# Nine of 49 destination tiles of a graph convolution summed edge by edge, and what moves with it

## The chip, the cores and the metric

The kernel runs on one core of a Trainium2 chip. The metric is the device time of one execution in microseconds. Before the change it is 2289.46 us, the median of three runs (2287.98 to 2290.44).

## The reference

There are 6250 nodes with 256 features and 206250 edges, sorted by destination. The edges contain one loop per node, and the convolution adds one more.

```
def conv(z, W, b):                     # row, col: source and destination of an edge
    h = z @ W
    msg = h[row] * (dis[row] * dis[col])[:, None]       # dis = 1/sqrt(degree)
    return segment_sum(msg, col, n) + b
z = batchnorm(relu(conv(layernorm(x), W0, b0)))
z = batchnorm(relu(conv(z, W1, b1)))
x = x + z
x = x + moe_block(layernorm(x))        # 16 experts, two per token, layernorm behind it
```

## The kernel before

Nodes are padded to 49 tiles of 128. Both convolutions are done as dense products: for each destination tile `t` there is a matrix of edge counts, 49 blocks of 128 x 128 (how many edges go from source `s` of block `h` to destination `d`), and the tile's sum is 49 matmuls of a count block with the 128 x 512 block `h` of `m.h`. The 512 columns are the 256 features in two parts, a rounded high part and the rest (lines 366 and 370). The two halves of the sum are added later.

The stages run one behind the other, with a barrier of all engines between them:

- Edge stage (line 101): packs source and destination of each edge into one word, stores the words to DRAM (`m.codes`), finds where each pair of destinations starts, fetches the edges by indirect DMAs from GpSimd (lines 197 and 202), and leaves `keyT` and `loT`: for each destination pair, up to 126 edges by high and low part of the source. It works in 7 windows of 8 tiles. It also counts the edges and sets the flags `GOOD` and `BAD`; under `BAD` a much slower general path runs.
- Input stage (line 391): 25 batches of two tiles. SyncE loads `x`, VectorE takes statistics (lines 451 and 463), ScalarE the root (493), GpSimd normalises both tiles (430), TensorE transposes (476) and multiplies by W0 (484), ScalarE and VectorE write the two parts of `m.h`.
- Build stage (line 588): for step `t`, in eight places `q`, VectorE makes the one-hots of 8 destination pairs (lines 630 and 636), TensorE multiplies them to counts (674), and in the same place six or seven matmuls of the product of tile `t - 1` follow (683). ScalarE copies the counts out of PSUM (706); ScalarE and VectorE convert them to bytes (714 and 656), and SyncE stores these, 784 KB per tile (731), for the second convolution. The tail of tile `t - 2` (scale, add, transpose, relu, statistics, store; lines 531 to 585) is spread over the places: the add in place 1, the transpose in 3, the relu in 4, the statistics in 5. GpSimd fills a DRAM buffer with zeros (742). Steps 4 to 47 are a hardware loop of two steps.
- Norm and project (lines 968 and 996): batch norm, product with W1, new `m.h`; 49 tiles are loaded one by one.
- Product stage (line 1073): the second convolution. The bytes are loaded again (1112), widened by VectorE and ScalarE (1100 and 1102), and 49 matmuls per tile follow (1166), in a hardware loop for most steps.
- Gate, route, expert and combine stages: the MoE block, which the change does not touch. The expert stage is written out without a hardware loop and mixes matmuls with indirect DMAs of GpSimd.

The order of the work inside a stage is the order in which each engine's instructions are written. `wait(engine, sem, n)` and `wait_ge` hold the engine, and everything behind it on this engine, until the count is reached.

Of the kernel before, what the change touches and what calls it, by code (L numbers as in the profile page):

```python
# [33 lines left out]
P = 128  # L34
# [15 lines left out]
WT = 7  # L50
# [8 lines left out]
GOOD, BAD = 0, 1  # L59
MT = -(-(2 * N + (P - 1) * NE) // P)  # L60
# [32 lines left out]
def edge_stage(nc, m, src, dst, columns):  # L93
    ROW = 4 * P
    SHIFT = CODE - 7
    with ExitStack() as ctx:
# [27 lines left out]
        sums, bad = sb("sums", [P, 2], F32), sb("bad", [P, 1], F32)  # L124
# [10 lines left out]
        s_degrees = sem("window_degrees_ready")  # L135
# [5 lines left out]
        def load(engine, to, vector, s_pads_set, s_in):  # L141
            for first, end in pieces:
                if first == 96:
                    engine.wait_ge(s_pads_set, 1)
                engine.dma_start(to[first:end, :], vector[first * CH:end * CH].rearrange("(p c) -> p c", c=CH)).then_inc(s_in, 16)
            engine.dma_start(to[full:full + 1, 0:E - full * CH], vector[full * CH:E].rearrange("(a c) -> a c", a=1)).then_inc(s_in, 16)

        with nc.Block() as block:
# [11 lines left out]
            def _(act):  # L160
                load(act, src_i, src, s_pads_src, s_src_in)
                for w in range(WT + 1):
                    if w < WT:
# [10 lines left out]
            def _(pool):  # L174
# [9 lines left out]
                pool.iota(table_i[:], pattern=[[1, NT], [1 << SHIFT, BD], [0, 2]], base=0, channel_multiplier=0).then_inc(s_const, 1)  # L184
                step(pool.iota(iota_i[:], pattern=[[1, P]], base=0, channel_multiplier=0))
# [20 lines left out]
            def _(dve):  # L206
# [4 lines left out]
                dve.wait_ge(s_const, 6 + WT)  # L211
                step.later(dve.tensor_copy(bound[:], bound_i[:]))
                step.later(dve.tensor_scalar(least[:], first_i[:], float(1 << CODE), None, ALU.mult))
                step.later(dve.tensor_scalar(base[:], first_i[:], float(1 << SHIFT), None, ALU.mult))
                step.later(dve.tensor_copy(m.iota4[:], m.iota16[:].unsqueeze(2).to_broadcast([P, P, 4])))
# [25 lines left out]
                def unpack(w):  # L241
                    q = w % 2
                    dve.wait_ge(s_slots[w], 16 * BW)
                    wait(dve, s_lo, w - 1)
                    dve.tensor_scalar(lo_i[:, q, :, :], code[:, w, :, :], P - 1, None, ALU.bitwise_and).then_inc(s_lo_i, 1)
# [5 lines left out]
                def copy_keys(w):  # L251
                    q = w % 2
                    dve.wait_ge(s_key_t, w + 1)
                    dve.tensor_scalar(block_columns(m.keyT, w), pt[q][:], 500.0, -500.0, ALU.min, ALU.max).then_inc(s_ev, 1)
                    dve.wait_ge(s_ev, w + 1)
                    wait(dve, s_degrees, w - 1)
                    step(dve.tensor_scalar(mine[:, q, :, 0], block_columns(m.keyT, w), float(1 << SHIFT), None, ALU.is_lt))
                    dve.scalar_tensor_tensor(out=mine[:, q, :, 1], in0=block_columns(m.keyT, w), scalar=float(2 << SHIFT), in1=mine[:, q, :, 0],
                                             op0=ALU.is_lt, op1=ALU.subtract).then_inc(s_mine, 1)

                for w in range(3):
                    find(w)
                for w in range(WT):
                    unpack(w)
                    if w + 3 < WT:
                        find(w + 3)
                    if w >= 1:
                        copy_keys(w - 1)
                copy_keys(WT - 1)
# [6 lines left out]
                step(dve.tensor_scalar(bad[:], row_ps[:, 0:1], float(E + NPAD), None, ALU.not_equal))  # L276
                step(dve.tensor_tensor(bad[:], bad[:], row_ps[:, 1:2], ALU.add))
                step(dve.tensor_scalar(m.flags[:, BAD:BAD + 1], bad[:], 0.0, None, ALU.is_gt))
                step(dve.tensor_scalar(m.flags[:, GOOD:GOOD + 1], bad[:], 0.0, None, ALU.is_equal))

            @block.tensor
            def _(pe):
# [13 lines left out]
                for w in range(WT):  # L296
                    pe.wait_ge(s_lo, w + 1)
                    wait(pe, s_ev2, w - 1)
                    for j in range(BW):
                        last = pe.transpose(lt[w % 2][:].rearrange("p (b j) -> p j b", j=BW)[:, j, :], lo[:, w % 2, j, :], m.ident[:])  # L300
                    last.then_inc(s_lo_t, 1)
# [4 lines left out]
                    last.then_inc(s_key_t, 1)  # L306
                    if w >= 1:
                        degrees(w - 1)
                degrees(WT - 1)
                pe.wait_ge(s_sums, 1)  # L310
                pe.matmul(row_ps[:, 0:2], m.ones[:], sums[:], start=True, stop=True).then_inc(s_total, 1)
# [73 lines left out]

def input_stage(nc, m, x, w0):

    RING, LHS = 4, 3
    with ExitStack() as ctx:
        sem = m.sem  # L390

        def sb(name, shape, n):
# [5 lines left out]
        st, mv, root, rstd = sb("ln0_stats", [P, 2, 6], 2), sb("ln0_mv", [P, 2, 2], 3), sb("ln0_root", [P, 2], 2), sb("ln0_rstd", [P, 2], 3)  # L398
# [3 lines left out]
        s_w, s_st, s_mv, s_root, s_rstd, s_xn, s_tr, s_zero, s_lhs, s_h = (sem(n) for n in (  # L402
            "w0_in", "ln0_stats_ready", "ln0_mv_ready", "ln0_root_ready", "ln0_rstd_ready", "xn_ready", "xt_ready", "x_tail_zeroed",
            "lhs0_ready", "h0_ready"))
        s.hi, s.split = sem("h0_hi_ready"), sem("h0_split")

        with nc.Block() as block:
            @block.sync
            def _(sp):
# [12 lines left out]
                for b in range(2, NB):  # L422
                    load(b)

            @block.gpsimd
            def _(pool):
                for b in range(NB):
                    pool.wait_ge(s_rstd, b + 1)
                    for t in range(tiles_of(b)):
                        last = pool.tensor_scalar(xs[b % RING][:, t, :], xs[b % RING][:, t, :], mv[b % 3][:, t, 0:1], rstd[b % 3][:, t:t + 1],  # L430
                                                  ALU.subtract, ALU.mult)
                    last.then_inc(s_xn, 1)

            @block.vector
            def _(dve):
                for r in range(3):
                    dve.memset(mv[r][:], 1.0)
                for b in range(NB + 5):
# [3 lines left out]
                    if 1 <= b <= NB:  # L442
                        a = b - 1
                        dve.wait_ge(s_root, a + 1)
                        wait(dve, s_xn, a - 2)
                        dve.reciprocal(rstd[a % 3][:], root[a % 2][:]).then_inc(s_rstd, 1)
# [6 lines left out]
                    if b >= 5:  # L453
                        a = b - 5
# [3 lines left out]
                    if b < NB:  # L458
                        dve.wait_ge(s_st, b + 1)
                        wait(dve, s_root, b - 2)  # L460
                        wait(dve, s_xn, b - 2)
                        for t in range(tiles_of(b)):
                            last = dve.bn_aggr(mv[b % 3][:, t, :], st[b % 2][:, t, :])
                        last.then_inc(s_mv, 1)

            @block.tensor
            def _(pe):
                pe.wait_ge(s_w, 16)
                for b in range(2, NB + 3):
                    if b - 2 < NB:  # L470
                        a = b - 2
                        pe.wait_ge(s_xn, a + 1)
                        wait(pe, s_lhs, a - 1)
                        for t in range(tiles_of(a)):
                            for c in range(2):
                                last = pe.transpose(pt[a % 2][:, t * D + c * P:t * D + (c + 1) * P], xs[a % RING][:, t, c * P:(c + 1) * P], m.ident[:])
                        last.then_inc(s_tr, 1)
                    if b >= 3:
                        a = b - 3
# [8 lines left out]
            def _(act):  # L488
                for b in range(NB + 4):
                    if b < NB:  # L490
                        act.wait_ge(s_mv, b + 1)
                        wait(act, s_rstd, b - 1)
                        act.activation(root[b % 2][:], mv[b % 3][:, :, 1], ACT.Sqrt, bias=m.eps[:, 0:1]).then_inc(s_root, 1)
                    if 2 <= b < NB + 2:
                        a = b - 2
                        n = tiles_of(a)
# [3 lines left out]
                    if b >= 4:  # L500
                        a = b - 4
# [3 lines left out]

# [85 lines left out]

def build_stage(nc, m):
    RING = 2
    AHEAD = 4
    BY_VECTOR = (2, 4, 6)
    with ExitStack() as ctx:
        sem = m.sem

        s = tail_buffers(ctx, nc, m, "_b", m.b0)
# [3 lines left out]
        bytes_ = [ctx.enter_context(nc.sbuf_tensor(f"count_bytes{i}", [P, NT, P], U8)) for i in range(2)]  # L603
        zero = ctx.enter_context(nc.sbuf_tensor("zero_row", [P, D], F32))
# [3 lines left out]
        s_bst = [sem(f"bytes_stored{i}") for i in range(2)]  # L608
        s_zero, s_zeroed = sem("zero_set"), sem("slots_zeroed")
        by_scalar = GROUPS - len(BY_VECTOR)  # L610

        def steps(engine, body):


            for t in range(4):
                body(t, t % 2, t // 2, True, t >= 1, t >= 2)
            with engine.Fori(0, (NT - 4) // 2) as i:
                for k in range(2):
                    body(i * 2 + (4 + k), k, i + 2, True, True, True)
            body(NT - 1, (NT - 1) % 2, (NT - 1) // 2, True, True, True)  # L620
            body(NT, NT % 2, NT // 2, False, True, True)
            body(NT + 1, (NT + 1) % 2, (NT + 1) // 2, False, False, True)

        def eighth(q):

            return q * 6, (q + 1) * 6 if q < GROUPS - 1 else NT

# [12 lines left out]
        with nc.Block() as block:  # L640
            @block.vector
            def _(dve):
                with when(dve, m, GOOD):
                    def step(t, r, u, build, prod, tail):
                        for q in range(GROUPS):
                            if build:
                                wait(dve, s_group, t * GROUPS + (q - AHEAD + 1))
                                blocks = slice(t * UNITS + q * 8, t * UNITS + q * 8 + 8) if isinstance(t, int) else bass.ds(t * UNITS + q * 8, 8)
                                key_onehots(dve, key1[q % AHEAD], m.keyT[:, blocks])
                                lo_onehots(dve, lo1[q % AHEAD], m.loT[:, blocks])  # L650
                            if prod and q in BY_VECTOR:
                                if q == BY_VECTOR[0]:
                                    dve.wait_ge(s_ev, t * GROUPS)
                                    wait(dve, s_bst[1 - r], 16 * (u + (r - 1)))
                                first, end = eighth(q)
                                dve.tensor_copy(bytes_[1 - r][:, first:end, :], counts[1 - r][:, first:end, :].bitcast(F32)).then_inc(s_byte_v, 1)
# [1329 lines left out]
```

## Time and profile before

| | us |
|---|---|
| median of three runs | 2289.46 |
| the profiled execution, its own time | 2285.55 |
| its span | 2283.80 |
| edge and input stage (to the first count matmul) | 162 |
| build stage | 765 |
| norm and project stage, up to the first product matmul | 69.5 |
| product stage | 560.5 |
| gate to combine | 727 |

The profile is of one execution. Engines are named PE (TensorE; PEld its weight loads), DVE (VectorE), ACT (ScalarE), POOL (GpSimd) and SP (SyncE). Times are from the start of the span. TensorE is busy for 1966.1 us of the span (86%), VectorE for 1147.7, ScalarE for 1078.2, GpSimd for 478.8. A difference of two starts tells the cadence of an engine better than its busy time, since instructions overlap at their ends.

### The profile page before, as it was taken

The numbers are of one execution on the slowest core, as the hardware profiler recorded it, in microseconds if no ns is written. First come the engines' busy times: TensorE is split into PE (matmuls) and PEld (weight loads), VectorE is DVE, ScalarE is ACT, GpSimd is POOL, SyncE is SP. The second block draws the span as 40 slices with busy tenths as digits, with TensorE's granted clock in tenths as the row PEclk, the third lists the DMA queues.
The fourth block names the chain that finished last, engine by engine and source line by source line (L and its number), as shares of the span: only waits on it lengthen the run. The fifth ranks groups of instructions, "written<-read, shape, count | busy, mean of one in ns | idle before, by whom it ended". The sixth has DMA issues, their size and how long they took to land. (4 is left out here: it accounts for less than half of the span.)

```text
span 2283.8 us, 40233 instructions
## 1 busy us (share of the span) xinstructions
PE 1966.1 (86%) x12414; PEld 1620.9 (71%) x12414; DVE 1147.7 (50%) x2701; ACT 1078.2 (47%) x1868; POOL 478.8 (21%) x411
## 2 busy tenths in 40 slices
PE   1579999999999999689999999995525999999950
PEld 1467777777777777578888888884415988889840
DVE  6666767767777676442222222223556333333348
ACT  0357777777777777542222222223613333333334
POOL 5660000000000000000000000001330666666644
PEclk9989999999999999899999999997957999999985
DMA  3333111111111111332222222213775888888868
GB/s 97 81 99 119 66 51 65 63 60 57 63 65 51 63 65 52 114 112 82 83 82 83 82 83 82 84 63 113 214 223 151 210 202 205 206 206 208 202 172 259
DMA packets 162470, 264.90 MB, mean 116 GB/s; under 512 B 21342, under 2 KB 113884, under 8 KB 162228
## 3 DMA queue, kind: packets, MB, share of 16 engines
q1 hardware_dynamic: 136988, 220.03, 28.7%
q0 software_dynamic: 25056, 40.61, 10.8%
q10 hardware_dynamic: 312, 2.92, 0.4%
q8 instruction: 50, 0.82, 0.1%
q14 instruction: 64, 0.52, 0.1%
HBM read 175.71 MB, written 94.22 MB: 118 GB/s over the span
## 5 line engine op out<-in xcount | busy, mean ns | idle before, releaser
L683 PE MATMUL sum_ps_b<-h,counts 128*128 128x512 f32 x2401 | 653.1, 408 | 0.0
L1166 PE MATMUL sum_ps_p<-h,wide 128*128 128x512 f32 x2401 | 559.5, 393 | 8.5 <-DVE wide L1100 8.5
L1166 PEld LDWEIGHTS sum_ps_p<-h,wide 128*128 128x128 f32 x2401 | 449.1, 189 | 100.8 <-DVE wide L1100 8.9
L683 PEld LDWEIGHTS sum_ps_b<-h,counts 128*128 128x128 f32 x2401 | 423.0, 189 | 71.7
L706 ACT ACTIVATE counts<-group_ps 128x784 fp32r<-128x784 f32 x392 | 323.5, 825 | 201.5 <-PE group_ps L674 201.4
L1248 POOL MEMSET gate_w_sb<- 128x256 f32 x1 | 0.3, 306 | 1405.1 <-POOLq L332 1405.1
L636 DVE TENSOR_TENSOR lo_onehot<-iota,loT 128x1024 bf16<-128x1024 f16 x392 | 267.8, 683 | 0.0
L674 PEld LDWEIGHTS group_ps<-key_onehot,lo_onehot 128*128 128x128 bf16 x3136 | 176.8, 116 | 101.1 <-issue 84.4
L674 PE MATMUL group_ps<-key_onehot,lo_onehot 128*128 128x98 bf16 x3136 | 227.3, 215 | 5.7 <-DVE lo_onehot L636 5.7
L630 DVE TENSOR_TENSOR key_onehot<-key_table,keyT 128x784 bf16<-128x784 f16 x392 | 218.2, 557 | 2.1 <-PE group_ps L674 1.1
L1726 PE MATMUL ye_ps<-ew,hidT 128*128 x912 | 215.6, 379 | 0.0
L714 ACT ACTIVATE count_bytes<-counts 128x768 uint8<-128x768 f32 (+1 forms) x245 | 209.9, 858 | 0.0
L1689 POOL DMA_INDIRECT moe_sums<-ye,slot_target x114 | 182.0, 1596 | 94.0 <-DVE ye L1766 93.7
L540 DVE SCALAR_TENSOR_TENSOR z_p<-sum_ps_p,dis,low_p 128x256 f32<-128x256 f32 x49 | 23.7, 484 | 343.6 <-ACT low_p L534 343.6
L534 ACT ACTIVATE low_p<-sum_ps_p,dis 128x256 f32<-128x256 f32 x49 | 23.2, 474 | 341.7 <-PE sum_ps_p L1166 341.7
L1726 PEld LDWEIGHTS ye_ps<-ew,hidT 128*128 128x128 f32 x912 | 164.7, 190 | 17.7
L1766 DVE SCALAR_TENSOR_TENSOR ye<-ye_ps,token_weight,ye 128x256 f32<-128x256 f32 x114 | 55.2, 484 | 201.4 <-PE ye_ps L1726 201.4
L1679 POOL DMA_INDIRECT xe<-token_rows,slot_source x114 | 112.3, 985 | 122.0 <-POOLq L332 58.3
L1713 PE MATMUL hidT_first_ps<-xeT,expert_w 128*128 128x128 f32 x912 | 121.5, 276 | 0.1
L1713 PE MATMUL hidT_second_ps<-xeT,expert_w 128*128 128x128 f32 x912 | 121.1, 276 | 0.0
L1773 DVE TENSOR_SCALAR hidT<-hidT_first_ps,b_columns 128x128 f32<-128x128 f32 x228 | 69.7, 346 | 101.4 <-PE hidT_first_ps L1713 101.0
L1738 ACT ACTIVATE xeT<-xe_ps 128x256 f32<-128x256 f32 x114 | 43.7, 383 | 161.7 <-PE xe_ps L1701 161.7
(244 smaller groups left out, 2151.7 us busy)
## 6 DMA issues: line engine op xcount, KB each, us to landing
expert_w<-in_L_ffn_w SPq DMA_DIRECT2D x114, 512.0 KB, 4.5
counts<-count_bytes SPq DMA_DIRECT2D x49, 784.0 KB, 3.3
bytes_in<-counts SPq DMA_DIRECT2D x49, 784.0 KB, 4.3
y_parts<-moe_sums SPq DMA_DIRECT2D x48, 256.0 KB, 3.3
ew<-in_L_ffn_w SPq DMA_DIRECT2D x4, 2048.0 KB, 17.8
moe_sums<-zero_row POOLq DMA_DIRECT2D x1, 6784.0 KB, 22.6
z_t<-zt_b SPq DMA_DIRECT2D x49, 128.0 KB, 1.7
zt_in<-z_t SPq DMA_DIRECT2D x49, 128.0 KB, 2.2
```

The costliest lines, as they stand in the source:

```text
L630: dve.tensor_tensor(out[:], m.iota2[:].unsqueeze(1).to_broadcast([P, 4, KEYS, 2]), column.rearrange("p (g c) -> p g c", g=4).unsqueeze(2). ...
L636: dve.tensor_tensor(out[:], m.iota4[:].unsqueeze(1).to_broadcast([P, 2, P, 4]), column.rearrange("p (g c) -> p g c", g=2).unsqueeze(2).to_ ...
L674: last = pe.matmul(group_ps[q % RING][:, 4 * g + c, 0:KEYS], lo1[q % AHEAD][:, g, :, c], key1[q % AHEAD][:, 2 * g + c // 2, :, c % 2], sta ...
L683: last = pe.matmul(s.sum_ps[1 - r][:], counts[1 - r][:, h, :], m.h[:, h, :, :].rearrange("p a d -> p (a d)"), start=(h == 0), stop=(h == N ...
L706: act.activation(counts[r][:, :, q * 16:(q + 1) * 16].rearrange("p h (v d) -> p h v d", d=BD), group_ps[q % RING][:, :, 0:KEYS].rearrange( ...
L714: act.activation(bytes_[1 - r][:, first:end, :], counts[1 - r][:, first:end, :].bitcast(F32), ACT.Copy).then_inc(s_byte, 1)
L1166: last = pe.matmul(s.sum_ps[r][:], counts[r][:, h, :], m.h[:, h, :, :].rearrange("p a d -> p (a d)"), start=(h == 0), stop=(h == NT - 1))
L1679: pool.indirect_dma_start(out=xe[t % XE][:], out_offset=None, in_=m.rows, in_offset=bass.IndirectOffsetOnAxis(ap=m.source[:, t:t + 1], axi ...
L1689: pool.indirect_dma_start(out=m.acc, out_offset=bass.IndirectOffsetOnAxis(ap=m.target[:, a:a + 1], axis=0), in_=ye[a % YE][:], in_offset=N ...
L1713: last = pe.matmul(hps[c // 2][a % 2][:, c % 2 * P:(c % 2 + 1) * P], w1[a % WE][:, k, c * P:(c + 1) * P], xT[a % 2][:, k, :], start=(k == ...
L1726: last = pe.matmul(yps[a % 2][:, 0:D], hT[a % 2][:, k, :], m.ew2[k][:, bass.ds(e, 1), :].rearrange("p o f -> p (o f)"), start=(k == 0), st ...
L1773: last = dve.tensor_scalar(hT[a % 2][:, c, :], hps[0][a % 2][:, c * P:(c + 1) * P], m.b1t[:, bass.ds(e * 4 + c, 1)], 0.0, ALU.add, ALU.max)
```

## The change

Tiles 0 to 39 (`NN = 40`) are summed as before. Tiles 40 to 48 (`NG = 9`) have no counts in either convolution. Each is summed in 36 chunks of 128 edges (`CHUNKS`): GpSimd fetches the 128 source rows of `h` (2 KB each) from a copy of `m.h` in DRAM by an indirect DMA, VectorE makes a 128 x 128 one-hot of the destinations, TensorE multiplies them, 128 x 512, and adds in PSUM. One matmul with the identity adds the loop. Nine chunks go into each of the steps 1 to 36, of both stages, at the places that `PLACES` gives. There are eight row buffers and eight one-hot buffers.

```diff
+CHUNKS = 36
+NG = 9
+GSTEPS = 4
+GFIRST = 1
+PLACES = ((0, 0, 2, 2, 2, 1, 1, 1), (1, 1, 1, 1, 1, 1, 1, 2))
+def store_h(sp, b, m, s):
+    sp.wait_ge(s.split, 2 * b + n)
+    sp.dma_start(row_tiles(m.hrows, b), m.h[:, 2 * b:2 * b + n, :, :]...).then_inc(m.h_kept, 16)
+def gather_load(pool, n, m, g, s):
+    wait(pool, s.chunk, n - GROWS + 1)
+    pool.indirect_dma_start(out=g.rows[n % GROWS][:], in_=m.hrows, in_offset=...m.edge_src[:, k, c:c + 1]...)
+def gather_onehot(dve, n, m, g, s):
+    wait(dve, s.chunk, n - GONES + 1)
+    dve.tensor_scalar(g.one[n % GONES][:], m.iota16[:], m.edge_dst[:, k, c:c + 1], None, ALU.is_equal)
+def gather_sum(pe, n, m, g, s):
+    if c == 0:
+        wait(pe, s.z, s.place[NN + k - 1] + 1 if k else 0)
+        pe.matmul(s.edge_ps[:], g.ident[:], m.h[:, NN + k, :, :]..., start=True, stop=False)
+    pe.wait_ge(g.hot, n + 1)
+    pe.wait_ge(g.rows_in[n % GROWS], 16 * (n // GROWS + 1))
+    pe.matmul(s.edge_ps[:], g.one[n % GONES][:], g.rows[n % GROWS][:]..., stop=(c == CHUNKS - 1))
```

With it come these:

- Edge stage: low parts are unpacked for 5 windows of 7 only; five small VectorE operations and two small matmuls find where the edges of the nine tiles start and check that they fit.
- Input stage: of each batch GpSimd normalises the first tile and ScalarE the second (`scale`, `bias`); the ring of inputs grows from 4 to 6; GpSimd fetches the edge words of the nine tiles in nine indirect DMAs, one ahead of each of the batches 12 to 20; VectorE splits them in four operations behind the last batch; SyncE stores `m.h` to DRAM, 512 KB per batch, eight batches behind the loads.
- Project stage: the same stores (`store_h` behind every second load from tile 8 on, the rest at the end).
- Build and product stage: GpSimd and SyncE first wait until all 25 stores are in DRAM (`m.h_kept`), on SyncE ahead of the first load of bytes in the product stage. On GpSimd the gathers stand behind the DMA that writes the zeros. Bytes are stored by eighths of a tile from four small buffers. The tail has one buffer of each kind where it had two; for a dense tile it moves: low part in place 4, add in 5, transpose and relu in 6, statistics in 7. The edge tiles' tail comes every fourth step: low 0, add 1, transpose and relu 2, statistics 3.
- The hardware loops of both stages are written out.

```diff
-                            if tail and q == 1:
-                                tail_add(dve, t - 2, r, m, s)
-                            if tail and q == 5:
-                                tail_stats(dve, t - 2, r, m, s, ...)
+                            for n in chunks_at(t, q):
+                                gather_onehot(dve, n, m, g, s)
+                            if q == 5 and a >= 0:
+                                stream_add(dve, a, m, s)
+                            if q == 7 and a >= 0:
+                                stream_stats(dve, a, m, s)
 ...
+                with when(pool, m, GOOD):
+                    pool.wait_ge(m.h_kept, 16 * NB)
+                    for n in range(NG * CHUNKS):
+                        gather_load(pool, n, m, g, s)
```

## Rows read from the trace of the kernel before

**Rows 1.** Busy time by stage: start:end, length, then each engine; clock, DMA share, GB/s.
```profile
162.00:927.00 765.00, 761.58 (x5635) 587.65 (x5635) 537.20 (x1074) 551.34 (x783) 1.17 (x1) 0.99 0.17 69
996.50:1557.00 560.50, 559.50 (x2497) 460.95 (x2497) 146.18 (x193) 155.50 (x194) 0.00 (x0) 0.99 0.24 79
1700.00:2206.00 506.00, 461.24 (x3200) 420.03 (x3200) 179.38 (x545) 189.02 (x473) 294.29 (x228) 0.96 0.83 199
```
**Rows 2.** Timeline of TensorE in a build step: start, length, line, tiles, count.
```profile
502.15 1.64 PE L683 MATMUL sum_ps_b<-h,counts 128*128 128x512 f32 x6
503.63 0.38 PE L548 MATMUL zt_ps_b<-ident,z_b 128*128 128x128 f32 x2
...
519.10 0.38 PE L548 MATMUL zt_ps_b<-ident,z_b 128*128 128x128 f32 x2
```
**Rows 3.** Timeline of ScalarE, two tiles of the product stage.
```profile
1204.10 0.47 ACT L534 ACTIVATE low_p<-sum_ps_p,dis 128x256 f32<-128x256 f32 x1 [6.91 <-PE sum_ps_p L1166]
...
1215.38 0.47 ACT L534 ACTIVATE low_p<-sum_ps_p,dis 128x256 f32<-128x256 f32 x1 [6.82 <-PE sum_ps_p L1166]
```
**Rows 4.** Timeline of TensorE and GpSimd, one batch of the input stage.
```profile
106.06 0.66 PE L476 MATMUL xt_ps<-ident,x_rows 128*128 128x128 f32 x4 [0.22 <-POOL x_rows L430]
106.55 1.89 PE L484 MATMUL h_ps<-w_sb,lhs 128*128 128x256 f32 x8
...
106.19 2.42 POOL L430 TENSOR_SCALAR x_rows<-x_rows,ln_mv,ln_rstd 128x256 f32<-128x256 f32 x2 [0.18 <-DVE ln_rstd L446]
```
**Rows 5.** Timeline of GpSimd, indirect DMAs one behind the other in the edge stage.
```profile
38.70 0.95 POOL L202 DMA_INDIRECT code<-edge_codes,start_i  x1 [0.30 <-issue]
39.95 1.09 POOL L202 DMA_INDIRECT code<-edge_codes,start_i  x1 [0.30 <-issue]
```
**Rows 6.** DMA queue, 26 to 33 us: packets, MB, share of 16 engines.
```profile
q0 software_dynamic: 429, 1.40, 67.8%
```
**Rows 7.** DMA issues, microseconds to landing: rows of 2 KB, 128 per DMA.
```profile
row_i<-edge_codes,row_start_i POOLq DMA_INDIRECT x7, 3.7
```
**Rows 8.** Timeline of VectorE: 128 x 128 with scalars by partition.
```profile
958.66 0.34 DVE L1050 TENSOR_SCALAR lhs<-zt_in,bn_scale,bn_offset 128x128 f32<-128x128 f32 x1
```
**Rows 9.** Timeline of GpSimd and of TensorE at the start of the build stage.
```profile
160.60 2.57 POOL L742 DMA_DIRECT2D moe_sums<-zero_row  x1 [0.31 <-POOL zero_row L740]
...
175.87 1.62 PE L683 MATMUL sum_ps_b<-h,counts 128*128 128x512 f32 x6
```
**Rows 10.** DMA queue of GpSimd, 160 to 190 us (the zeros).
```profile
q0 software_dynamic: 1712, 6.95, 60.2%
```
**Rows 11.** Timeline of ScalarE and VectorE around a tail in the build stage.
```profile
505.14 0.62 ACT L557 ACTIVATE zt_b<-zt_ps_b,b_sb 128x128 f32<-128x128 f32 x2
...
505.90 0.49 DVE L564 BATCH_NORM_STATS2 z_stats<-zt_b 128x128 f32 x2 [2.97 <-ACT zt_b L557]
506.31 0.55 DVE L630 TENSOR_TENSOR key_onehot<-key_table,keyT 128x784 bf16<-128x784 f16 x1
506.77 0.69 DVE L636 TENSOR_TENSOR lo_onehot<-iota,loT 128x1024 bf16<-128x1024 f16 x1
```
**Rows 12.** DMA queue of SyncE, 1020 to 1550 us (44 byte loads, 47 stores).
```profile
q1 hardware_dynamic: 12962, 41.36, 23.5%
```
**Rows 13.** Timeline of TensorE: the project stage and the start of the product stage.
```profile
942.91 45.09 PE L1041 MATMUL h_ps<-w_sb,lhs 128*128 128x256 f32 x196 [16.09 <-DMA w_sb<-in_L_gnn_W]
996.55 17.81 PE L1166 MATMUL sum_ps_p<-h,wide 128*128 128x512 f32 x65 [8.55 <-DVE wide L1100]
```
**Rows 14.** DMA queue of SyncE, 930 to 990 us (49 loads of 128 KB).
```profile
q1 hardware_dynamic: 7328, 6.69, 39.3%
```
**Rows 15.** DMA queue of SyncE, 1700 to 2200 us (weights, rows of 2 KB).
```profile
q1 hardware_dynamic: 44949, 67.60, 40.0%
```
**Rows 16.** Timeline of VectorE, 38 to 41 us.
```profile
38.74 0.43 DVE L245 TENSOR_SCALAR lo_i<-code 128x512 int32<-128x512 int32 x1 [2.33 <-DMA code<-edge_codes,start_i]
...
39.53 0.69 DVE L248 TENSOR_TENSOR key<-high,key_base 128x512 f32<-128x512 int32 x1
```

More of the change, by code:

```diff
@@ new lines, in stream_transpose, with stream_relu @@
+def stream_transpose(pe, t, m, s):
+    pe.wait_ge(s.z, s.place[t] + 1)
+    wait(pe, s.relu, 2 * s.place[t])
+    for c in range(2):
+        last = pe.transpose(s.zt_ps[:, c * P:(c + 1) * P], s.z_t[:, c * P:(c + 1) * P], m.ident[:])
+    last.then_inc(s.tr, 1)
+def stream_relu(act, t, m, s):
+    act.wait_ge(s.tr, s.place[t] + 1)
+    wait(act, s.stats, 2 * s.place[t])
+    wait(act, s.store, 16 * s.place[t])
+    for c in range(2):
+        act.activation(s.zt_t[:, c, :], s.zt_ps[:, c * P:(c + 1) * P], ACT.Relu, bias=s.bias[:, c:c + 1]).then_inc(s.relu, 1)
@@ new lines, in stream_stats, with stream_store, edge_tail @@
+def stream_stats(dve, t, m, s):
+    dve.wait_ge(s.relu, 2 * (s.place[t] + 1))
+    for c in range(2):
+        dve.bn_stats(m.stats[:, c, t * 6:(t + 1) * 6], s.zt_t[:, c, 0:LAST if t == NT - 1 else P]).then_inc(s.stats, 1)
+def stream_store(sp, t, m, s):
+    sp.wait_ge(s.relu, 2 * (s.place[t] + 1))
+    sp.dma_start(m.zT.bitcast(F32).rearrange("(r d) -> r d", d=D)[t * P:(t + 1) * P, :], s.zt_t[:].rearrange("p c n -> p (c n)")).then_inc(s.store, 16)
+def edge_tail(t):
+    k, rest = divmod(t - GFIRST, GSTEPS)
+    return NN + k - 1 if rest == 0 and 0 < k <= NG else None
@@ new lines, in tail_order, with gather_buffers @@
+def tail_order(lag):
+    return [tile for t in range(NN + lag) for tile in (edge_tail(t), t - lag) if tile is not None and tile >= 0]
+def gather_buffers(ctx, nc, m, tag):
+    g = Names()
+    g.rows = [ctx.enter_context(nc.sbuf_tensor(f"edge_rows{tag}{i}", [P, 2 * D], F32)) for i in range(GROWS)]
+    g.one = [ctx.enter_context(nc.sbuf_tensor(f"edge_onehot{tag}{i}", [P, P], F32R)) for i in range(GONES)]
+    g.ident = ctx.enter_context(nc.sbuf_tensor(f"ident_r{tag}", [P, P], F32R))
+    g.rows_in = [m.sem(f"edge_rows_in{tag}{i}") for i in range(GROWS)]
+    g.hot, g.ident_set = m.sem(f"edge_onehots_ready{tag}"), m.sem(f"ident_r_set{tag}")
+    return g
@@ L592, in build_stage, with chunks_at @@
+def chunks_at(t, place):
+    t -= GFIRST
+    if not 0 <= t < NG * GSTEPS:
+        return ()
+    p = PLACES[min(t % GSTEPS, 1)]
+    first = t * (CHUNKS // GSTEPS) + sum(p[:place])
+    return range(first, first + p[place])
 def build_stage(nc, m):
@@ L738, in _ @@
+                    sp.wait_ge(s.store, 16 * NT)
+                    for r in range(BYTES):
+                        sp.wait_ge(s_bst[r], 16 * NN * GROUPS // BYTES)
             @block.gpsimd
@@ L1019, in _ @@
                     load(t)
+                    if t >= 8 and t % 2 == 0:
+                        store_h(sp, (t - 8) // 2, m, s)
+                for b in range((NT - 1 - 8) // 2 + 1, NB):
+                    store_h(sp, b, m, s)
             @block.scalar
@@ L1903, in program @@
     m.rows = dram("token_rows", [NPAD, RW], F32)
+    m.hrows = dram("h_rows", [NPAD, 2 * D], F32)
     m.acc = dram("moe_sums", [MOE, D], F32)
```

508 lines of the change are left out of this document (336 added, 172 removed).

## The prediction

> **What bounds the kernel now.** I read the busy times by stage first, then the timelines of the stages that the change touches, then the DMA queues. In the build stage TensorE is busy for 761.6 of 765 us, in the product stage for 559.5 of 560.5, at a granted clock of 0.99, the upper of its two levels (2.4 GHz); VectorE and ScalarE reach 70% and 72% in the first and 28% in the second, GpSimd does nothing, and the DMA engines are busy for 17% and 24% [rows 1]. So these two stages, 58% of the span, go at TensorE's pace, and what counts is how much TensorE work a tile costs. The transposes of two neighbouring tiles start 15.47 us apart in the build stage [rows 2]; six product matmuls there take 503.63 - 502.15 = 1.48 us, 0.247 each. A tile of the product stage takes 11.28 us [rows 3], 0.230 per matmul. The input stage goes by GpSimd: TensorE waits 0.22 us per batch for it [rows 4].
>
> **Build stage.** Nine dense steps go: 9 x 15.47 = 139.2 us. In come 9 x 37 = 333 matmuls of the same size. At 0.230 they take 76.6 us, at 0.247 82.3 us; I take 0.24, 79.9 us, since half of them stand next to a change of shape. Net -59.3 (-63 to -57). A step with chunks is then 15.47 + 9.25 x 0.24 = 17.7 us long.
>
> Its supply: GpSimd issues one indirect DMA every 1.25 us (0.95 and 0.30 idle), 1.39 when the slow form comes [rows 5]; nine take 11.3 to 12.5 us of 17.7. The chip moves such rows of 2 KB at 1.40 MB / (0.678 x 7 us) = 295 GB/s [rows 6], 0.9 us for 262 KB. They land 3.7 us after issue [rows 7], and eight buffers reach back 8 x 1.96 us. VectorE: 537.2 / 49 = 11.0 us per step now [rows 1], nine one-hots at 0.34 or less [rows 8] add 3.1, the edge tail a quarter of about 1 us; 14.3 of 17.7. All of this lies beside TensorE's work and costs nothing as long as it is in time. It isn't in two places:
>
> - The first chunk. It is due when the products of place 2 in step 1 end, at 175.87 + 1.62 = 177.5 us [rows 9]. Its gather stands behind the zeros in GpSimd's queue. These are issued until 160.60 + 2.57 = 163.2 and take 0.602 x 30 = 18.1 us [rows 10], to 181.3; 0.9 us of rows and some 2 us of landing follow: 184. TensorE waits about +7 (0, if the queue lets the gather pass, to +11, if the last stores of `h` are in the way). The wait for these stores adds nothing itself: the last, 0.52 MB, needs about 1.6 us and its landing, and GpSimd issues zeros meanwhile.
> - The tail in places 6 and 7. VectorE's statistics now stand ahead of the one-hots of the next step's place 0, and TensorE has only place 7 behind the transposes: 0.4 for the counts, 7 x 0.247 and two chunks, 2.6 us. The chain beside it is relu 0.62, a gap of 0.14, statistics 0.41, two one-hots 0.46 + 0.69 [rows 11] and two hand-overs as long as that gap: 2.6 us. That is even. Nine steps have one chunk less there (0.24 us short), three have none (0.5): +3 (0 to +20).
>
> **Product stage.** 9 x 11.28 = 101.5 us go, 333 x 0.230 = 76.6 come: -24.9. A step has 11.28 + 9.25 x 0.23 = 13.4 us. GpSimd needs 11.3 to 12.5, the tightest place of the change. The DMA engines: bytes and tails take 0.235 of all 16 now, 2.65 us per tile [rows 12], nine gathers 8.1 us, together 10.7. Both fit, so I add no stall.
>
> **Project stage and the start of the product.** The stage now stores 12.8 MB beside its 6.4 MB of loads. Two tiles take TensorE 2 x 45.09 / 49 = 1.84 us [rows 13]. Loads of 128 KB went at 6.69 MB / (0.393 x 60 us) = 283 GB/s [rows 14], 0.46 us each. A store of 512 KB in rows of 2 KB isn't in the trace: at 283 it takes 1.85 us, at the 385 GB/s of the zeros [rows 10] 1.36, at the 67.60 MB / (0.400 x 500 us) = 338 of a queue with 2 KB rows [rows 15] 1.55. I take the last, its rows being of the same size. Two tiles then need 2 x 0.46 + 1.55 = 2.47 us of DMA against 1.84 of TensorE: the stage becomes bound by DMA. Up to the last load stand 49 x 0.46 + 20 x 1.55 = 53.5 us, with 0.9 for W1, 8 x 0.46 = 3.7 lost while nothing is there to store, and some 2 of landing: it ends near 939 + 60 = 999, where the last matmuls ended at 988.0 before. Five stores still follow (7.8 us and landing, from 997): 1007. Only then does SyncE issue the first bytes; before, 996.55 - 988.0 = 8.55 us passed from the last matmul to the first product [rows 13], of which I take 2 to lie ahead of that load. New start: 1007 + 6.5, +17 against 996.55 (+8 at 385 GB/s, +24 at 283). If the stores were free, nothing of it would remain.
>
> The Trainium skill (DMA: Bandwidth & Descriptors, Specifications) gives a core some 358 GB/s of HBM. Two tiles would ask for 786 KB in 1.84 us, 427 GB/s; by the page they take 2.2 us, and the term would be about +11. The zeros went faster than the page allows, the two queues with reads slower.
>
> **Input stage.** GpSimd's 2.42 us per batch [rows 4] are halved; ScalarE gets one instruction. Then TensorE is next: 106.55 + 1.89 - 106.06 = 2.38 us, against 2.60 now. But in nine batches GpSimd has 1.21 + 1.25 + a hand-over, 2.6 us, as before; and from batch 8 on DMA asks for 0.92 + 1.55 = 2.47 us. 16 x 0.2 - 1 for four VectorE operations at the end: -2 (-7 to +5).
>
> **Edge stage.** Two unpackings of 0.43 us go [rows 16]; five small operations behind the last fetch come, at most as long each: +1 (0 to +2). The input rows, the written-out loops and the byte stores by eighths I cost at nothing: the expert stage issues 3200 matmuls in 506 us at a DMA share of 0.83 and keeps TensorE busy for 461 [rows 1], and it has no hardware loop; byte buffers come round every four places, over 8 us.
>
> **Sum.** -59.3 + 7 + 3 - 24.9 + 17 - 2 + 1 = -58 us. The profiled execution took 2285.55 (span 2283.80 and 1.75 around it), 3.9 under the median shown. 2285.55 - 58 = 2227.5; in terms of the median 2231.
>
> **Rivals.**
>
> - *Free stores.* The gather passes the zeros, the tail chain is just in time, stores run at 385 GB/s: -59.3 - 24.9 + 8 - 1 = -77, 2212. For it: at 385 GB/s two tiles of the project stage ask for 2.0 us of DMA, hardly above TensorE's 1.84. Against: the zeros were written alone, and the stores run among loads.
> - *VectorE late in each build step.* The chain of places 6 and 7 comes out 0.6 us longer than place 7: 40 x 0.6 = 24 instead of 3, 2252. For it: the slack worked out is nil. Against: ScalarE has no copy between transposes and relu there.
> - *Rows too late in the product stage (slower than before).* Place: the wait for row buffers in the chunk matmuls. A chunk may take 13.4 / 9 = 1.49 us. Each 0.1 us above costs 36 x 0.9 = 32 us; from 1.67 us the whole gain of 58 is gone, at 1.8 us the time is 2231 + 101 = 2332. For it: 1.39 is seen [rows 5], and DMA would be busy for 80% of a step. Against: mean issue 1.25, transport 1.2.
> - *GpSimd held by VectorE in the build stage (slower).* The slower of the two DMAs ran beside a VectorE instruction with two inputs from SBUF, the 0.95 one beside an instruction with one [rows 5, 16]. The one-hots of the build stage have two, 8 x 1.15 = 9.2 us of a step. If GpSimd stood still beside them, a gather would take 1.25 x 17.7 / 8.5 = 2.6 us, a step 23.4: 36 x 5.7 = +205, 2436. It decides from 2.15 us per gather. Against: the row shows 0.14 us for 0.69, which makes 9 x 1.5 = 13.5 us at most. The Trainium skill (GPSIMD Engine Reference, Specifications) states this contention for such instructions; the rows agree on its kind, not on a size like this.
> - *The new checks don't hold.* If a tile's edges didn't fit into 36 x 128 = 4608, the general path would run, far slower. A tile has 206250 / 48.8 = 4226 edges on average.
>
> **Chances.** The forecast 0.47 (2215 to 2250 by its own bounds), free stores 0.18, late VectorE 0.20, late rows 0.08, GpSimd held 0.05, checks 0.02. What this kernel can tell from no change is about 0.2%, 5 us. Faster: 0.85; slower: the last three less a part that stays small, 0.13; same 0.02. The range 2200 to 2270 leaves out the slow rivals and the best corner of free stores, some 0.2.
>
> **What would show it.** In the profile after: build stage near 715 us, its transposes 17.7 us apart with chunks; a single wait of TensorE for the first rows near 180 us, and none later; VectorE's statistics ending within 0.3 us of TensorE's need at each step; product cadence 13.4 us; project stage 10 us longer at a DMA share above 0.8, and SyncE waiting for the stores ahead of the bytes. A wait of TensorE for rows in most steps, or a gather above 1.49 us on GpSimd, would make it wrong.

## The result, and the profile after

The changed kernel takes 2225.8 us (median of four, 2223.55 to 2226.9) against 2289.08 before (median of four; the 2289.46 above is that of three): a ratio of 0.9722, with a 95% interval of [0.9705, 0.9739]. In another session it was 0.9741 [0.9728, 0.9754]. The forecast was 2231. The profiled execution took 2226.09 us, span 2224.3; 2283.8 before, so 59.5 us of span have gone. They come from these stretches of TensorE's timeline:

| stretch (TensorE) | before | after | difference |
|---|---|---|---|
| start to the first count matmul (edge and input stages) | 162.0 | 157.2 | -4.8 |
| to the last product matmul of the build | 763.3 | 716.0 | -47.3 |
| to the first matmul of the second project stage | 17.6 | 18.7 | +1.1 |
| its projections, first to last | 45.1 | 54.2 | +9.1 |
| to the first product | 8.55 | 10.74 | +2.2 |
| product stage | 559.5 | 534.9 | -24.6 |
| to the gate stage's first matmul | 16.2 | 18.7 | +2.5 |
| the rest, which the change doesn't touch | 711.5 | 713.9 | +2.4 |

The rest varies by some 8 us between profiles of kernels that have it in common (TensorE's part of it took 622.9 to 630.6), so its +2.4 means nothing.

Busy time of the build, of the way from there to the product, and of the product, after (columns as in [rows 1]):
```profile
157.20:874.50 717.30, 706.30 (x4951) 548.41 (x4951) 510.03 (x1226) 458.89 (x665) 382.81 (x324) 0.98 0.63 183
874.50:956.90 82.40, 51.12 (x199) 36.03 (x197) 43.61 (x109) 43.18 (x102) 6.03 (x5) 0.84 0.75 267
956.90:1493.00 536.10, 535.01 (x2390) 440.30 (x2391) 195.94 (x547) 135.51 (x184) 349.79 (x320) 1.00 0.71 227
```
TensorE still has 706.3 of 717.3 us in the build and 535.0 of 536.1 in the product. The DMA share has gone from 0.17 to 0.63 and from 0.24 to 0.71, GpSimd from nothing to 383 and 350 us, and the two stages have grown shorter by what TensorE no longer does.

All waits of TensorE in the build, after (what for, total, times, longest):
```profile
PE edge_sum_ps_b L797 <- DMA edge_rows_b<-h_rows,edge_src: 7.1, 1, 7.1
PE group_ps L900 <- DVE key_onehot L847: 5.9, 1, 5.9
PE group_ps L900 <- DVE lo_onehot L853: 2.1, 8, 0.4
PE zt_ps_b L730 <- DVE z_b L722: 1.1, 1, 1.1
PE group_ps L900 <- ACT counts L939: 0.4, 1, 0.4
```
There is one wait for rows, as the prediction had it; the 5.9 us stand ahead of the stage's first count matmul. The place where it happens, and a step in the middle, which answers to [rows 2]:
```profile
172.78 0.39 PE L794 MATMUL edge_sum_ps_b<-h,ident_r_b 128*128 128x512 f32 x1
180.26 1.47 PE L797 MATMUL edge_sum_ps_b<-edge_rows_b,edge_onehot_b 128*128 128x512 f32 x2 [7.09 <-DMA edge_rows_b<-h_rows,edge_src]
181.53 0.88 PE L900 MATMUL group_ps<-key_onehot,lo_onehot 128*128 128x98 bf16 x8
182.19 2.91 PE L910 MATMUL sum_ps_b<-h,counts 128*128 128x512 f32 x6
...
510.33 0.39 PE L730 MATMUL zt_ps_b<-ident,z_b 128*128 128x128 f32 x2
...
527.83 0.38 PE L730 MATMUL zt_ps_b<-ident,z_b 128*128 128x128 f32 x2
```
The step has 17.50 us. Every fourth step also carries an edge tile's transposes and has 18.3; the mean of four is 17.7, as forecast. After the wait six product matmuls take 2.91 us, where they take 1.62 to 1.65 in the step in the middle. The next view says why: busy time in three stretches there, the granted clock third from the end.
```profile
157.00:180.20 23.20, 14.32 (x107) 10.82 (x107) 17.39 (x41) 10.46 (x13) 10.80 (x9) 0.65 0.98 357
180.20:186.00 5.80, 5.74 (x21) 3.94 (x22) 2.00 (x4) 1.56 (x2) 2.44 (x3) 0.50 0.79 278
186.00:190.00 4.00, 4.00 (x29) 3.28 (x28) 2.42 (x5) 1.80 (x3) 2.85 (x4) 0.94 0.59 174
```
TensorE stood still for 7.1 us and then ran at 0.50, the lower level (1.2 GHz), for another 5.8.

The start of the product, after: TensorE and below it SyncE's issues (start, duration, count). It answers to [rows 13].
```profile
943.86 2.28 PE L1288 MATMUL h_ps<-w_sb,lhs 128*128 128x256 f32 x8 [0.43 <-ACT lhs L1274]
956.89 3.35 PE L1426 MATMUL sum_ps_p<-h,wide 128*128 128x512 f32 x7 [10.74 <-DVE wide L1340]
...
939.30 8.24 SPq L445 DMA_DIRECT2D h_rows<-h  x5
950.08 7.16 SPq L1352 DMA_DIRECT2D bytes_in<-counts  x3
```
The last projection ends at 946.1, the first bytes are issued at 950.08, when the stores of `h` have landed; before, this took 2.0 us in place of 3.9.

### The profile page after: what moved, and what is told of

The parts are those of the page before. It is cut to its first block and busy times, and to the rows that moved or that the text cites. A ratio compares the mean times of both kernels' runs of the same rounds, so it can differ in the third digit from the quotient of the medians.

```text
span 2224.3 us, 37254 instructions
## 1 busy us (share of the span) xinstructions
PE 1887.2 (85%) x11618; PEld 1556.4 (70%) x11618; DVE 1174.3 (53%) x3250; ACT 973.3 (44%) x1762; POOL 1197.6 (54%) x1046
## 5 line engine op out<-in xcount | busy, mean ns | idle before, releaser
L910 PE MATMUL sum_ps_b<-h,counts 128*128 128x512 f32 x1960 | 534.2, 409 | 0.0
L779 POOL DMA_INDIRECT edge_rows_b<-h_rows,edge_src x324 | 382.8, 1182 | 261.1 <-PE edge_sum_ps_b L797 222.9
L779 POOL DMA_INDIRECT edge_rows_p<-h_rows,edge_src x324 | 355.8, 1098 | 291.9 <-DMA h_rows<-h 148.7
L1426 PE MATMUL sum_ps_p<-h,wide 128*128 128x512 f32 x1960 | 497.8, 393 | 10.7 <-DVE wide L1340 10.7
L1426 PEld LDWEIGHTS sum_ps_p<-h,wide 128*128 128x128 f32 x1960 | 365.7, 189 | 86.1 <-DVE wide L1340 11.1
L910 PEld LDWEIGHTS sum_ps_b<-h,counts 128*128 128x128 f32 x1960 | 346.6, 190 | 59.0
L939 ACT ACTIVATE counts<-group_ps 128x784 fp32r<-128x784 f32 x320 | 264.5, 827 | 200.0 <-PE group_ps L900 198.4
L853 DVE TENSOR_TENSOR lo_onehot<-iota,loT 128x1024 bf16<-128x1024 f16 x320 | 220.5, 689 | 0.0
L1987 PEld LDWEIGHTS ye_ps<-ew,hidT 128*128 128x128 f32 x912 | 164.7, 190 | 17.7
L797 PE MATMUL edge_sum_ps_b<-edge_rows_b,edge_onehot_b 128*128 128x512 f32 x324 | 119.7, 396 | 7.1 <-DMA edge_rows_b<-h_rows,edge_src 7.1
L1340 DVE CAST wide<-bytes_in 128x1920 fp32r<-128x1920 uint8 x80 | 93.1, 1166 | 59.9 <-PE sum_ps_p L1426 53.6
## 6 DMA issues: line engine op xcount, KB each, us to landing
ew<-in_L_ffn_w SPq DMA_DIRECT2D x4, 2048.0 KB, 18.6
```

The lines of the kernel that those rows point to most:

```text
L779: pool.indirect_dma_start(out=g.rows[n % GROWS][:], out_offset=None, in_=m.hrows, in_offset=bass.IndirectOffsetOnAxis(ap=m.edge_src[:, k, ...
L797: pe.matmul(s.edge_ps[:], g.one[n % GONES][:], g.rows[n % GROWS][:].bitcast(F32R), start=False, stop=(c == CHUNKS - 1)).then_inc(s.chunk, 1)
L853: dve.tensor_tensor(out[:], m.iota4[:].unsqueeze(1).to_broadcast([P, 2, P, 4]), column.rearrange("p (g c) -> p g c", g=2).unsqueeze(2).to_ ...
L910: last = pe.matmul(sum_ps[b % 2][:], counts[b % 2][:, h, :], m.h[:, h, :, :].rearrange("p a d -> p (a d)"), start=(h == 0), stop=(h == NT ...
L939: act.activation(counts[r][:, :, q * 16:(q + 1) * 16].rearrange("p h (v d) -> p h v d", d=BD), group_ps[q % RING][:, :, 0:KEYS].rearrange( ...
L1426: last = pe.matmul(sum_ps[t % 2][:], counts[t % 2][:, h, :], m.h[:, h, :, :].rearrange("p a d -> p (a d)"), start=(h == 0), stop=(h == NT ...
```

## Experiments

Ratios are to the kernel before, in the same session. A stage's length is read from TensorE's timeline as in the table; where the build is counted from its first product matmul, the changed kernel's is 707.1 us.

**Zeros behind the gathers.**
```diff
-        pool.dma_start(m.acc[NPAD:MOE, :] ..., zero ...)
         for n in range(NG * CHUNKS):
             gather_load(pool, n, m, g, s)
+        pool.dma_start(m.acc[NPAD:MOE, :] ..., zero ...)
```


> The 6.95 MB of zeros get a row of their own and are issued on GpSimd's queue behind the 324 gathers. Theory (the first gathers wait behind the zeros, and the wait drops TensorE's clock to half for the next 6 us): the 7.1 us wait of the first chunk goes, the clock stays at 1.0, 10 us less than the changed kernel: about 2216 us. Rival (the first rows wait for the stores of h): nothing changes, 2226 us, and the 7 us wait stays.


Measured: 2224.48 us, 0.9731 [0.9715, 0.9747], no faster than the changed kernel. Yet the wait of the first chunk is gone, and the first step is 9.9 us shorter (19.0 against 28.9). The clock behind the first chunk, columns as above:
```profile
176.00:190.00 14.00, 14.00 (x98) 10.76 (x96) 9.69 (x23) 7.67 (x10) 10.49 (x9) 1.00 0.61 175
```
The build as a whole is shorter by only 2.6. The rest is given back near its end; TensorE and ScalarE there:
```profile
813.86 0.57 PE L898 MATMUL group_ps<-key_onehot,lo_onehot 128*128 128x98 bf16 x8 [1.03 <-DVE lo_onehot L853]
814.25 1.64 PE L908 MATMUL sum_ps_b<-h,counts 128*128 128x512 f32 x6
819.74 0.84 PE L898 MATMUL group_ps<-key_onehot,lo_onehot 128*128 128x98 bf16 x8 [3.85 <-DVE lo_onehot L853]
820.37 2.91 PE L908 MATMUL sum_ps_b<-h,counts 128*128 128x512 f32 x6
...
817.52 0.63 ACT L739 ACTIVATE zt_b<-zt_ps_b,b_sb 128x128 f32<-128x128 f32 x2 [5.52 <-DMA z_t<-zt_b]
```
The zeros, issued at 794.45, take 27.7 us to land at a DMA share of 0.9 and more. SyncE's small stores of `z` come late behind them, ScalarE's relu waits for its one buffer, VectorE's statistics for the relu, TensorE for the one-hots behind them, and then its clock halves again (0.50 from 820.0 to 823.5). The theory is right on the cause of the first wait and wrong on what the move is worth: in one piece the zeros need a place where nobody needs the DMA engines for some 25 us, and neither the start of the build nor its end was one.

**Chunks one step later.** `GFIRST = 1` becomes `GFIRST = 2`.


> The chunks start one step later in both layers (step 2 in place of 1); zeros and stores stay where they are in the changed kernel. Theory: the first rows are there long before their place, the 7.1 us wait of the build's first chunk and the half clock behind it go, and nothing is put on the queues later: 10 us less, 2216 us. Rival (as with the zeros moved to the end, what is saved comes back later in the build): 2 to 4 us less, 2222 us or more.


Measured: 2216.5 us, 0.9696 [0.9679, 0.9712]; the build 701.0 us from its first product, 6.2 shorter, between theory and rival. The rows are no longer waited for, but the zeros, where they were, still make TensorE wait 1.82 us at 183.38 behind VectorE's one-hots (VectorE itself stood 3.01 us for a buffer of bytes that SyncE had to store), and six of the next matmuls take 2.40 in place of 1.64.

**Zeros in parts.**
```diff
         for n in range(NG * CHUNKS):
             gather_load(pool, n, m, g, s)
+            if n % 20 == 20 - 1 and n // 20 < parts:
+                zeros(n // 20)              # 4 of 53 row tiles
 ...
```


> The zeros alone: own row, 14 parts of up to 0.52 MB, one behind every 20th gather of the build. Theory (in one piece they keep the 16 DMA engines for 18 to 24 us and whoever needs rows or byte buffers then waits; in parts nobody does): no wait at the first chunk nor at the build's end, 9 to 10 us less than the changed kernel: 2216 us. Rival (the build loses as much spread over its steps): 2223 us or more.


Measured: 2215.79 us, 0.9702 [0.9689, 0.9715], the changed kernel beside it 2226.76. The build is 10.2 us shorter (696.9 from its first product, against 707.1). TensorE's waits there:
```profile
PE group_ps L900 <- DVE lo_onehot L855: 8.2, 12, 5.5
PE zt_ps_b L730 <- DVE z_b L722: 1.1, 1, 1.1
```
None is for rows; the 5.5 us stand ahead of the first count matmul, the 1.1 ahead of the last transpose, and no other is over 0.41. So the zeros in one piece cost 10 us: 7.1 of waiting and 3 of the clock.

**Bytes ahead of the wait for the stores.**
```diff
-sp.wait_ge(m.h_kept, 16 * NB)
 load(0)
 load(1)
+sp.wait_ge(m.h_kept, 16 * NB)
```


> In the product SyncE issues the first two loads of bytes before it waits for the stores of h. Theory (the second project stage is long because loads and stores share the DMA engines; the wait costs only the 2 us by which the bytes are issued later after the last projection, 3.9 us against 2.0): 2 us less, 2224 us, TensorE's projections still take 54 us. Rival (the order on SyncE is the whole of the 11 us): 11 us less, 2215 us.


Measured: 2222.03 us, 0.9713 [0.9692, 0.9733]. By the times this can't be told from the changed kernel; in the profile the projections take 53.2 us and the gap before the product is 9.44 in place of 10.74. The rival's 11 us aren't there.

**No stores of the second layer's `h`.** The project stage's calls of `store_h` and the two waits for them go; the product sums nine tiles from layer-1 rows.


> The project stage leaves out its 25 stores of h, so that the product's nine fetched tiles are summed from layer-1 rows; all instructions of the product stay. Theory: the projections go from 54 us back to 45, the gap before the product from 10.7 to 8.6: 11 us less, 2215 us; the product unchanged. Rival (the stage is longer for another reason, code or barriers): under 3 us less, 2223 us or more.


Measured: 2216.4 us, 0.9685 [0.9664, 0.9706]. TensorE's projections and the start of the product:
```profile
893.26 44.30 PE L1284 MATMUL h_ps<-w_sb,lhs 128*128 128x256 f32 x196 [17.57 <-DMA w_sb<-in_L_gnn_W]
946.10 4.21 PE L1420 MATMUL sum_ps_p<-h,wide 128*128 128x512 f32 x9 [8.54 <-DVE wide L1336]
```
9.9 us less in the projections and 2.2 in the gap: the stores are the whole of what these two grew by. The 1.1 us ahead of the first projection they don't explain; it is 19.1 us here against 18.7 and, before, 17.6.

**Rows fetched once.** `gather_load` for the first eight chunks of a layer alone, and TensorE waits for these eight alone.


> Only the first eight chunks of each layer are fetched; the other 316 use the same eight buffers again, so the sums of the nine tiles are of other rows. Theory (GpSimd and the DMA engines keep ahead, the supply of rows is hidden): build and product keep their lengths, within 3 us of the changed kernel: 2223 to 2229 us. Rival (GpSimd's descriptors and 170 MB of row traffic slow VectorE or TensorE by the way): 10 us or more less, under 2216 us, with a shorter step in the build or the product.


Measured: 2222.59 us, 0.9718 [0.9701, 0.9735]; build 706.2 against 707.1, product 534.7 against 534.9. The same 620 us of the build, the changed kernel first, this one below:
```profile
200.00:820.00 620.00, 619.70 (x4379) 482.33 (x4378) 451.09 (x1102) 403.41 (x588) 361.33 (x306) 1.00 0.65 186
```
```profile
200.00:820.00 620.00, 619.92 (x4383) 482.27 (x4381) 450.49 (x1102) 403.40 (x587) 0.00 (x0) 1.00 0.17 56
```
With GpSimd at 0 in place of 361 us and a DMA share of 0.17 in place of 0.65, TensorE issues four matmuls more in 620 us and VectorE's 1102 instructions take 0.6 us less. The supply is hidden, and in these two stages it slows neither engine.

**Three steps of 12 chunks.**
```diff
-GSTEPS = 4
-PLACES = ((0, 0, 2, 2, 2, 1, 1, 1), (1, 1, 1, 1, 1, 1, 1, 2))
+GSTEPS = 3
+PLACES = ((0, 0, 2, 2, 2, 2, 2, 2), (1, 1, 1, 2, 2, 2, 1, 2))
```


> Each fetched tile is summed in three steps of 12 chunks in place of four of 9; the work is the same. Theory (supply is hidden only as long as GpSimd's 1.25 to 1.40 us per gather, its 0.30 us between two counted, is under TensorE's time per chunk): in the product a step of 12 chunks gives 1.18 us per chunk, so GpSimd sets 15.0 to 16.8 us per step against 14.1 of TensorE, for 27 steps 25 to 73 us more; the build (1.54 us per chunk) stays within 5 us: 2250 to 2300 us. Rival (there is room left): 2223 to 2229 us.


Measured: 2291.05 us, 1.0027 [1.0017, 1.0037]: the whole gain is gone. The build is 2.1 us longer, the product 63.3 (598.1). GpSimd's gathers in 440 us of the changed product, and in 510 us of this one (count, busy, mean in ns, idle before them by releaser):
```profile
L779 POOL DMA_INDIRECT edge_rows_p<-h_rows,edge_src x294 | 321.0, 1092 | 120.3 <-PE edge_sum_ps_p L797 60.7 <-issue 59.6
```
```profile
L779 POOL DMA_INDIRECT edge_rows_p<-h_rows,edge_src x308 | 335.0, 1088 | 93.9 <-issue 68.0 <-PE edge_sum_ps_p L797 25.9
```
A gather takes the same 1.09 us. In the changed kernel GpSimd waits 60.7 us for buffers to come free, up to 2.5 at a time; here no such wait is over 0.3, and TensorE waits 40.5 us in 32 places for rows; its mean clock in the product is 0.98 against 1.00, which adds to the 63.3. So (335.0 + 93.9) / 308 = 1.39 us per gather is what GpSimd can keep, and a step has 12 x 1.39 = 16.7 us in place of TensorE's 14.1. 27 such steps and 13 without chunks, at 11.36 us between TensorE's transposes, are 599 us; measured were 598.1.

**The changed input stage in the kernel before.** Fetched rows and stores left out of it.


> The kernel before with the changed input stage alone (second row tile of each batch scaled on ScalarE, six buffers), no fetched rows, no stores of h. Theory: batches come at TensorE's own 2.17 us in place of 2.60, so the input stage is 8 to 10 us shorter and the rest as before: 2276 to 2279 us. Rival (the cadence was only 0.1 us from TensorE's floor, as predicted): 2 us less, 2285 us or more.


Measured: 2274.43 us, 0.9957 [0.994, 0.9973], which is 9.8 us of that session's 2284.66. The first count matmul comes at 151.5 in place of 162.0. Two batches:
```profile
114.39 0.60 PE L487 MATMUL xt_ps<-ident,x_rows 128*128 128x128 f32 x4
114.83 1.89 PE L495 MATMUL h_ps<-w_sb,lhs 128*128 128x256 f32 x8
116.56 0.60 PE L487 MATMUL xt_ps<-ident,x_rows 128*128 128x128 f32 x4
```
2.17 us per batch, where the kernel before took 2.60: matmuls of two kinds overlap at both changes, not at one as I had worked out.

**The last input tile in a buffer of its own.** `xl`, zeroed at the stage's start and loaded ahead of batch 6.


> The last, short row tile of the input has a buffer of its own, zeroed at the start of the stage and loaded after the sixth batch. Theory (the stage ends with a bubble: the zeroing waits for VectorE's turn, then a load takes 5 us): the 5.8 us between the last two batches become 2.2 to 2.5, 3.5 us less: 2222 us. Rival (the last batch is late for another reason): no change, 2226 us.


Measured: 2218.75 us, 0.9712 [0.9696, 0.9728]; the first count matmul at 153.0 against 157.2. VectorE in the changed kernel shows what it removes: the zeroing at VectorE's turn, the load that can only then be issued, and 5.48 us until the statistics can start.
```profile
136.51 0.27 DVE L518 MEMSET x_rows<- 32x256 f32 x1
142.46 0.43 DVE L529 BATCH_NORM_STATS2 ln_stats<-x_rows 128x6 f32<-128x256 f32 x1 [5.48 <-DMA x_rows<-in_x]
```

**Spare semaphores.** In the kernel before, `spare = [sem(f"spare{i}") for i in range(11)]` in the product stage.


> The kernel before, with 11 semaphores more that nobody uses, allocated in the product stage; they are cleared and freed with the others behind it (73 in place of 62, as in the changed kernel). Theory (the 2.4 us that the changed kernel takes longer between the last product and the gate stage are the clearing of more semaphores): from the last product matmul to the gate's first matmul 18.7 us in place of 16.2. Rival (it is the program's other code or instruction loading): 16.2 us as before.


Measured, in a single run: 16.3 us. The theory falls. The 2.5 us stand also where only eight chunks are fetched (18.6) and not where only the input stage is changed (15.7). The traces show the place: VectorE's first instruction behind the product stage, before and, below it, after.
```profile
1562.75 2.82 DVE L980 BATCH_NORM_AGGREGATE bn_mv<-z_stats 128x2 f32<-128x294 f32 x2 [4.04 <-PEq L843]
```
```profile
1501.42 2.82 DVE L1222 BATCH_NORM_AGGREGATE bn_mv<-z_stats 128x2 f32<-128x294 f32 x2 [6.95 <-PEq L1085]
```
Between the two stages stands the general path, over which all engines branch. From its branch to the barrier behind it VectorE needs 0.6 us in the three kernels without summed edges and 3.1 to 3.8 in all those with them (3.47 in the changed kernel, where no other engine needs over 0.5). In that time, at 1498.8, the changed kernel's trace has a 16 KB packet on a queue that it calls instruction; the kernel before has none there. So it looks like the fetching of VectorE's code behind the branch, in a program with the loops written out; a kernel with summed edges that keeps its loops, which would show it, wasn't run.

**The changed kernel again.**


> The changed kernel itself, beside the two others: 2226 us, the same stage lengths as in its first profile within 2 us.


Measured: 2226.76 us; stages as before within 1.9 us (the most in the edge and input stages, 159.0 against 157.2), so a difference of 2 us between two profiles is little by itself.

**All that helped, together.**
```diff
-                    if t >= 8 and t % 2 == 0:
-                        store_h(sp, (t - 8) // 2, m, s)
 ...
+                    if t >= 8 and t % 4 == 0:
+                        store_h(sp, (t - 8) // 4, m, s)     # project: 11 stores, not 25
 ...
                     load(0)
                     load(1)
 ...
+                    for b in left[0:4]:
+                        store_h(sp, b, m, m.project)        # product: 4 here, 10 in steps 0 and 1
 ...
+                            for b in left[4 + 5 * t:9 + 5 * t]:
+                                store_h(sp, b, m, m.project)
```
with zeros in parts, the last tile apart and `GFIRST = 3`.


> Four edits to the changed kernel together: the last input tile in its own buffer; the zeros in 14 parts, one behind every 20th gather of the build; chunks from step 3 on in both layers; in the second layer one store of h per four tiles inside the project stage, the other 14 spread over the first two steps of the product, behind its loads of bytes. Theory (each of the costs found stands by itself): input 4 us less, build 9 to 10, projections 7 to 9, the gap before the product 1 to 2: 2200 us, 2195 to 2206. Rival (the stores and zeros take their time wherever they are put): 2214 us or more.


Measured: 2198.24 us (2197.5 to 2200.83), 0.9628 [0.9615, 0.9642], against 0.9741 [0.9728, 0.9754] of the changed kernel beside it: the fastest of all, 28.5 us under the changed kernel. Its project stage and start of the product:
```profile
876.08 47.85 PE L1303 MATMUL h_ps<-w_sb,lhs 128*128 128x256 f32 x196 [16.53 <-DMA w_sb<-in_L_gnn_W]
932.83 7.45 PE L1448 MATMUL sum_ps_p<-h,wide 128*128 128x512 f32 x24 [8.91 <-DVE wide L1355]
```
The projections take 47.9 us (54.2), the gap 8.9 (10.74), the build 697.3 (707.1), the input stage's end comes 5.8 us sooner, and the product keeps 534.5 though stores now lie in it. These four give some 24 of the 28.6 us between the two profiled spans; 4.3 lie in the rest, which no edit touches and which varies by as much.

## Why the prediction was right

The main terms held as worked out. *Build matmuls, -59.3 + 3:* with the zeros out of the way (in parts) the build is 57.1 us shorter than before, so the two terms together were -56.3 against -57.1. The tail in places 6 and 7, which I priced at +3, costs nearly nothing: three waits of 0.22 to 0.42 us in steps without chunks (its own summands, 9 x 0.24 + 3 x 0.5, give 3.7). *Product, -24.9:* -24.6. The 11.28 us of a tile were one interval of a ScalarE row that alternates between 11.27 and 11.45; TensorE's transposes are 11.36 apart, by which the term would have been -25.6. *Edge, +1:* the last flag is written at 79.62 against 78.64, +1.0. The first two are counts of TensorE's instructions times a duration from a row, in stages where nothing else is late, and they came out within 2%.

*First chunk, +7:* the wait is 7.09 us, and the runs show its cause to be the queue: GpSimd's gathers stand behind the zeros. What I left out is that TensorE's clock falls to its lower level after it; the wait costs 10.

*Project stage and start of the product, +17:* it was 12.4, of which the stores are 12.1. The term that was off is the DMA time of two tiles, 2.47 us. Eight tiles without a store at 0.92 are 7.4 of the 54.2 us; the other 41 then take 46.8 / 20.5 = 2.28 us a pair. SyncE's queue in the full part of the stage, 890 to 945 us (packets, MB, share):
```profile
q1 hardware_dynamic: 13125, 18.04, 92.6%
```
That is 18.04 MB / (0.926 x 55 us) = 354 GB/s, where I had mixed 283 for loads with 338 for stores. The figure of the Trainium skill (DMA: Bandwidth & Descriptors, Specifications), some 358 GB/s, by which the term was about +11, agrees with this mean; the zeros alone, at 385 [rows 10], are over it. The second part, SyncE's wait for the stores ahead of the bytes, is real but 2 us where I had 6: the last five stores are issued from 939.30 on, beside the last projections and not behind them.

*Input stage, -2:* -5.8, and -10.5 without the rest of the change. The failed step is TensorE's floor, 2.38 us per batch, taken as the sum of an end and a start; it is 2.17. In the changed kernel the fetches of codes then cost 0.30 in six batches (2.47 us each), 2.3 us more pass from the last W0 matmul to the first count matmul (5.9 against 3.6, where 1 was worked out), and the bubble ahead of the last tile, for which VectorE waited in the kernel before too (4.51 us), costs some 4.

*Not in the sum:* +2.5 between product and gate stage, VectorE's way past the general path, whose likely cause, the longer code, the prediction had put at nothing; and the spread of the rest.

*The rivals.* Of the three conditions of free stores only the tail chain held. Late VectorE isn't there. Rows too late wasn't there at nine chunks per step, and the run with twelve shows that its mechanism is real: its limit of 1.49 us per gather stands against the 1.39 that GpSimd can keep, and the kernel is as slow as before when 14.1 / 12 = 1.18 is asked. GpSimd held by VectorE shows in the build as 1.18 us per gather and 0.30 between two, 2.54 at most for one, where a step leaves 17.5 / 9 = 1.94; it isn't late, so it costs nothing. That VectorE is what makes it 1.18 in place of 0.95 no run shows. The edges fit, and the general path didn't run.

The sum was -58, the spans give -59.5: the build 2.0 worse, the stores 4.6 and the input stage 3.8 better, 4.8 worse behind the product. That the total is so near is in part luck: the misses have both signs and cancel. The median is 5 us under the forecast since the profiled execution before lay 3.9 under its median and the one after didn't.

## What to carry to other kernels

Where an engine is busy for its whole stage, price a change by that engine's instructions, and then go through every queue that the change shares; here the terms of the first kind were right within a microsecond or two, and what the runs gained further (some 24 us) lay in the second: a long write on a queue that others need, stores set all in one stage, a load behind a slow turn. Here a long transfer moved from one end of a full stage to the other only moved the wait; cut into pieces it disappeared. The hidden supply showed no cost until its rate was reached, and then a whole one: know how far that is (here 1.39 us of 1.49).

## What the runs showed of the hardware

A wait of 7.1 us, and one of 3.9, was followed by matmuls at the lower clock (six products 2.91 us for 1.64), one of 1.8 by a clock of 0.66 over the next 5 us (2.40): 10 us were lost for 7.1 of waiting, and 9.9 - 2.6 = 7.3 for 1.0 + 3.9. The whole program moved 447 MB in place of 265; in the build and the product, at a DMA share of 0.63 to 0.71, fetching the rows made no instruction of TensorE or VectorE slower that the profile shows. One write of 6.95 MB on GpSimd's queue made ScalarE wait 5.52 us for a 128 KB store on SyncE's.
